# Five tiles instead of four take half their heads over the whole table; masks in groups and a tile's first stages set apart

## The diff under test

`J0` goes from 28 to 27, so tile 27 too is done in `dense()`, as the first of five. Its ranks are made where those of the other tiles of the last chunk are, and its lists (`wide_lists`) inside the last recurrence, with two of their intermediates in other banks; the separate attention of tile 26 and `heads(27)` between the recurrence and `dense()` fall away. In the memory plan `raw` and `hs4` move behind what the recurrence still uses. `weave` now gives out as many masks as the time of the operations before them has earned (one for 1.75 us, three at most saved up), where it gave out one at most. In a tile's first steps `look` moves from step 1 to 3, `last_keys` from 4 to 6, `scores` from 5 to 8, `ask` from 6 to 9; VectorE does two more masks ahead of the next tile's ranks, and reaches mask 10 instead of 7 ahead of the softmax.

```diff
@@ -33,7 +33,7 @@
 
 GH = 4
 WH = H - GH
-J0 = BP - 4
+J0 = BP - 5
 GV = 2
 STEPS = NK * NK // 128
 
@@ -237,8 +237,10 @@
         Sel = wb(4096)
         Tab = [wb(4096) for _ in range(WH)]
         EB, DG = [wb(512) for _ in range(3)], [wb(1024) for _ in range(2)]
-        KV2, simT, hs4 = [wb(1024) for _ in range(2)], [wb(512) for _ in range(2)], [wb(64) for _ in range(4)]
-        raw, zero, shift = wb(512), wb(128), wb(1)
+        KV2, simT = [wb(1024) for _ in range(2)], [wb(512) for _ in range(2)]
+        zero, shift = wb(128), wb(1)
+        wide_at[0] = max(wide_at[0], 19200 + 8704)
+        raw, hs4 = wb(512), [wb(64) for _ in range(4)]
         S17, C17, gap, grow, rz, t17 = wb(64), wb(32), wb(2 * WH), wb(2 * WH), wb(2 * H), wb(2 * WH)
         pay_r, pos_r, w_r = RB[1][:, 0:GH * NC], RB[1][:, GH * NC:GH * NC + GH * TOPK], RB[1][:, 264:264 + GV * TOPK]
         ND = BP - J0
@@ -247,7 +249,7 @@
             return hs4[i % 4] if isinstance(i, int) and i >= J0 else hs[:, k * 64:k * 64 + 64]
 
         def kvs_of(i, k):
-            return KV2[k] if isinstance(i, int) and i >= J0 - 1 else KVs
+            return KV2[k] if isinstance(i, int) and i >= J0 else KVs
 
 
         names = """const xload wld fxp fxq fxf fxs fxst swp swe cff prodd cfd base_d eload xcl s0f s0e s_rdy pinit
@@ -302,8 +304,6 @@
             with eng.Fori(3, CH - 1) as c:
                 chunk(c, plan(c), TC * c - 2)
             chunk(CH - 1, plan(CH - 1), TC * CH - 6, False)
-            attend((J0 - 2, 0), (J0, 0, 0, CH))
-            heads(J0 - 1, 1)
             dense()
 
         block = ctx.enter_context(nc.Block())
@@ -815,13 +815,13 @@
                         if q == 0:
                             pe.wait_ge(s["st_e"], n + 1)
                             turn(nxt, nxt % 2, 0, 0)
-                        if q == 1:
+                        if q == 3:
                             pe.wait_ge(s["fr_hT"], nxt + 1)
                             pe.wait_ge(s["res_d"], g)
                             if n == 0:
                                 pe.wait_ge(s["bch"], BCH * J0)
                             look()
-                        if q == 6:
+                        if q == 9:
                             pe.wait_ge(s["kt_e"], g)
                             ask()
                         if q == 28:
@@ -830,9 +830,9 @@
                             pack(nxt)
                     if q == 1 and n >= 1:
                         rows(n - 1, GH - 1)
-                    if q == 4:
+                    if q == 6:
                         last_keys(*old)
-                    if q == 5:
+                    if q == 8:
                         scores(*old)
                     for m, stage in ((19, weights_t), (20, values), (21, out_t), (22, out_proj)):
                         if q == m:
@@ -1163,6 +1163,7 @@
 
             def dense():
                 act.wait_ge(s["dcon"], 2)
+                act.wait_ge(s["h1ok"], CH)
                 weigh(J0, J0 % 2)
                 pack(J0)
                 powers_of(0)
@@ -1177,11 +1178,13 @@
                         keep_dense(n - 1)
                     if nxt < BP:
                         if q == 0:
+                            if nxt - 4 >= J0:
+                                act.wait_ge(s["res_d"], nxt - 2)
                             take(nxt, nxt % 2, nxt - (BP - TC), CH)
                             turn(nxt, nxt % 2, 0, 0)
-                        if q == 1:
+                        if q == 3:
                             look(nxt)
-                        if q == 6:
+                        if q == 9:
                             ask(nxt, nxt % 2)
                         if q == 25:
                             weigh(nxt, nxt % 2)
@@ -1191,7 +1194,7 @@
                         keep_row(n - 1, GH - 1)
                     if 2 < q < 19:
                         diagonal(n, GV, q - 3)
-                    for m, stage in ((4, keys), (14, powers), (19, weights_t), (20, values), (21, out_t), (29, root)):
+                    for m, stage in ((6, keys), (14, powers), (19, weights_t), (20, values), (21, out_t), (29, root)):
                         if q == m:
                             stage(*old)
                     if q == 25:
@@ -1329,7 +1332,10 @@
                 last.then_inc(s["cd"], 1)
                 if tile is not None and not edge:
                     meanwhile(2, 3)
-                    front_b(tile + 1, 1)
+                    if isinstance(tile, int) and tile + 1 == J0:
+                        wide_lists(J0)
+                    else:
+                        front_b(tile + 1, 1)
                 meanwhile(4)
                 held(dve, "th_e", c + 1)
                 layer_norm(lnv, htok).then_inc(s["lnv_d"], 1)
@@ -1494,10 +1500,7 @@
                 weights_of(i, k)
                 for h in range(4):
                     head_sum(i, k, h)
-                if isinstance(i, int) and i + 1 == J0:
-                    wide_lists(J0)
-                else:
-                    front_b(i + 1, 1 - k)
+                front_b(i + 1, 1 - k)
                 for h in range(4, H):
                     head_sum(i, k, h)
 
@@ -1561,11 +1564,10 @@
 
             def weave(us):
 
-                due[0] += us
-                if due[0] >= PACE:
+                due[0] = min(due[0] + us, 3 * PACE)
+                while due[0] >= PACE and woven[0] < cap[0]:
                     due[0] -= PACE
-                    if woven[0] < cap[0]:
-                        mask(woven[0])
+                    mask(woven[0])
 
             def chain(ins, us):
                 ins.then_inc(s["tch"], 1)
@@ -1576,7 +1578,7 @@
             LISTED = [*range(GH), *range(H, H + GH)]
             DENSE = [*range(GH, H), *range(H + GH, 2 * H)]
             S17v, C17v = S17.rearrange("p (r k) -> p r k", r=2 * WH), C17.rearrange("p (r k) -> p r k", r=WH)
-            payw = pay_r.rearrange("p (h c) -> p h c", h=GH)
+            places = lambda f: (FB[2][:, 0:GH * NC], FB[1][:, 128:128 + GH * TOPK]) if f == J0 else (pay_r, pos_r)
 
             def ranks(values, best_, index, listed, rest, after):
 
@@ -1608,6 +1610,7 @@
 
             def wide_candidates(f):
                 k = f % 2
+                payw = places(f)[0].rearrange("p (h c) -> p h c", h=GH)
                 V.tensor_copy(Ifv[:, 0:GH], Iv[:, 0:GH])
                 chain(V.tensor_scalar(Ifv[:, H:H + GH], Iv[:, H:H + GH], float(NK), None, ALU.mult), 0.4)
                 for dst, src, nh in ((candv, Av, H), (payw, Ifv, GH)):
@@ -1621,7 +1624,7 @@
                         o += (b - a) * m
                 chain(last, 0.0)
                 ranks(candv, Vv, posv, [*range(GH)], [*range(GH, H)], C17v)
-                V.tensor_copy(pos_r, posu[:, 0:GH * TOPK])
+                V.tensor_copy(places(f)[1], posu[:, 0:GH * TOPK])
                 chain(V.tensor_copy(best, Vv[:, :, 0]), 0.5)
                 low, nx = t17[:, 0:WH], t17[:, WH:2 * WH]
                 V.tensor_tensor(low, Av[:, GH:H, 0], S17v[:, WH:2 * WH, 0], ALU.add)
@@ -1639,9 +1642,10 @@
 
             def wide_rows(f):
                 k = f % 2
+                payw = places(f)[0].rearrange("p (h c) -> p h c", h=GH)
                 eqv = eq.rearrange("p (g c) -> p g c", c=NC)
                 e4 = eq.rearrange("p (h k c) -> p h k c", h=GH, k=TOPK)
-                chain(V.tensor_tensor(eqv, pos_r.unsqueeze(2).to_broadcast([128, 64, NC]), iota.unsqueeze(1).to_broadcast([128, 64, NC]), ALU.is_equal), 3.5)
+                chain(V.tensor_tensor(eqv, places(f)[1].unsqueeze(2).to_broadcast([128, 64, NC]), iota.unsqueeze(1).to_broadcast([128, 64, NC]), ALU.is_equal), 3.5)
                 chain(V.tensor_tensor(e4, e4, payw.unsqueeze(2).to_broadcast([128, GH, TOPK, NC]), ALU.mult), 3.5)
                 chain(V.tensor_reduce(pick[:, 0:64], eqv, AX.X, ALU.add), 3.5)
                 V.tensor_tensor(rowidx[:, k * 128:k * 128 + 64], pick[:, 0:64], rowbase[:, 0:64], ALU.add).then_inc(s["idx"], 1)
@@ -1710,9 +1714,10 @@
                     rd = rz[:, k * H + GH:k * H + H]
                     chain(V.tensor_tensor(rd, rd, grow[:, k * WH:k * WH + WH], ALU.mult), 0.4)
                     dve.sem_inc(s["rzr"], 1)
+                    upto(t0 + 5)
                     if g + 1 < BP:
                         wide_ranks(g + 1)
-                    upto(t0 + 7)
+                    upto(t0 + 10)
                     softmax(g - 1)
                     upto(t0 + 17)
                     cap[0] = t0 + 21
@@ -1768,10 +1773,9 @@
                         nc.gpsimd.indirect_dma_start(KV[:, (h % 4) * 2048 + j * 128:(h % 4) * 2048 + j * 128 + 128], None, T["kvtab"],
                                                      bass.IndirectOffsetOnAxis(ap=rowidx[:, n:n + 1], axis=0)).then_inc(slot[h % 4], 16)
             tile(0, 0)
-            with pool.Fori(0, J0 // 2 - 1) as ii:
+            with pool.Fori(0, (J0 - 1) // 2) as ii:
                 for k in range(2):
                     tile(2 * ii + k + 1, 1 - k)
```

(1 more changed line is left out.)

## The program it belongs to

```python
sim = jnp.einsum('pbnhd,pkhd->pbnhk', q, pk_keys)
scores, idx = jax.lax.top_k(sim, PK_TOPK)                       # 2 x 8 heads x 64 keys -> 16
score = (scores[0][..., :, None] + scores[1][..., None, :]).reshape(b, n, HEADS, 256)
final_scores, pk_idx = jax.lax.top_k(score, FINAL_TOPK)
final_indices = jnp.take_along_axis(index, pk_idx, axis=-1)
kv_scores = jax.nn.softmax(final_scores, axis=-1)
k = jnp.einsum('bnhk,bnhkd->bnhd', kv_scores, keys_table[ind])   # rows of a 32768 x 64 table
v = jnp.einsum('bnhk,bnhkd->bnhd', kv_scores, values_table[ind])
...
out = causal_attention(q, k, v) @ Wo
```

## Baseline

| | |
|---|---|
| time, median of 3 | 5678.92 us (5652.65 to 5679.68) |
| profiled execution | 5659.01 us, span 5657.2 us |
| busy share of the span | TensorE 70%, VectorE 60%, ScalarE 32%, GpSimd 65% |
| chain that ended last, by engine | GpSimd 33%, TensorE 26%, VectorE 18%, issue 16%, DMA 4% |
| stretch 3000 to 4000 us, busy of 1000 | TensorE 689, VectorE 689, GpSimd 757 (791 instructions), granted clock 0.77 |
| stretch 5100 to 5200 us, busy of 100 | TensorE 5.5, VectorE 71.8, GpSimd 75.6, granted clock 0.50 |
| stretch 5400 to 5500 us, busy of 100 | TensorE 79.5, VectorE 73.7, ScalarE 40.4, GpSimd 55.5, granted clock 0.90 |

### One profiled run, no edit

How to read it: one execution, slowest core, us unless ns; L and a number is a source line. 1 busy time by engine, 2 the same in 40 slices (tenths; PEclk the granted TensorE clock), 3 DMA queues, 4 the chain that set the end, 5 groups by cost and what they waited for, 6 DMA issues and landing times.

```text
span 5657.2 us, 79062 instructions
## 1 busy us (share of the span) xinstructions
PE 3964.6 (70%) x27010; PEld 3355.8 (59%) x27010; DVE 3398.6 (60%) x8726; ACT 1838.5 (32%) x4530; POOL 3667.9 (65%) x3846
## 2 busy tenths in 40 slices
PE   7885688766875887657776777657786686721887
PEld 6774677655764776546665666546675576610565
DVE  0003654677268766576667766577666766586775
ACT  3431343223431443223332333223342333200434
POOL 0000677667567777777777777777777777777654
PEclk8886788777887887778777878868887788755998
DMA  3211333333333233333333243333333233232111
GB/s 111 66 61 52 103 113 112 104 94 108 104 106 104 73 109 107 104 105 113 113 113 105 62 114 109 108 105 113 113 86 104 85 113 113 74 126 53 43 43 31
DMA packets 292406, 534.02 MB, mean 94 GB/s; under 512 B 158448, under 2 KB 217728, under 8 KB 284080
## 3 DMA queue, kind: packets, MB, share of 16 engines
q0 software_dynamic: 122880, 251.90, 17.4%
q1 hardware_dynamic: 169136, 277.09, 15.0%
HBM read 475.61 MB, written 53.10 MB: 93 GB/s over the span
## 4 chain that ended last, share of the span: by engine, by line
POOL 33%; PE 26%; DVE 18%; issue 16%; DMA 4%; ACT 2%; SPq 0%; DVEq 0%; POOLq 0%; ACTq 0%
POOL arena L1768 33%; PE bank L472 4%; PE bank L541 4%; PE bank L499 3%; DVE arena L1487 3%; PE bank L572 2%; PE bank L587 2%; ACT arena L868 2%; PE bank L770 2%; PE bank L781 1%; DMA modes_mixed<-arena 1%; DVE arena L1372 1%; DVE arena L1381 1%; DVE arena L1375 1%; DVE arena L1489 1%
## 5 line engine op out<-in xcount | busy, mean ns | idle before, releaser
L1768 POOL DMA_INDIRECT arena<-in_kvtab,arena x3584 | 3425.0, 956 | 1790.5 <-issue 1091.0
L868 ACT ACTIVATE arena<-bank 128x512 f32<-128x512 f32 (+11 forms) x3652 | 1389.8, 419 | 2931.7 <-PE bank L472 769.1
L472 PE MATMUL bank<-arena 128*64 128x48 f32 x9216 | 814.2, 272 | 45.3 <-ACT arena L868 40.2
L472 PEld LDWEIGHTS bank<-arena 128*64 128x64 f32 x9216 | 796.6, 166 | 82.7 <-issue 82.2
L1489 DVE TENSOR_REDUCE arena<-arena 128x128 f32<-128x2048 f32 x224 | 820.7, 3664 | 33.0 <-DVE arena L1487 0.5
L1487 DVE TENSOR_TENSOR arena<-arena,bank 128x2048 f32<-128x2048 f32 x224 | 511.0, 2281 | 528.0 <-DMA arena<-in_kvtab,arena 518.6
L541 PE MATMUL bank<-arena 96*128 96x256 f32 x2048 | 511.5, 398 | 50.6 <-DVE arena L1250 36.5
L868 ACT ACTIVATE arena<-arena 128x128 f32<-128x128 f32 (+6 forms) x468 | 267.1, 606 | 642.7 <-DVE arena L1275 444.3
L541 PEld LDWEIGHTS bank<-arena 96*128 96x128 f32 x2048 | 391.7, 199 | 120.5 <-DVE arena L1250 30.1
L587 PE MATMUL bank<-arena 128*128 128x48 f32 x3072 | 439.5, 314 | 0.0
L587 PEld LDWEIGHTS bank<-arena 128*128 128x128 f32 x3072 | 437.5, 232 | 0.0
(11 more groups left out here) (220 smaller groups left out, 4875.3 us busy)
## 6 DMA issues: line engine op xcount, KB each, us to landing
arena<-in_fwt SPq DMA_DIRECT2D x32, 4608.0 KB
arena<-in_kvtab,arena POOLq DMA_INDIRECT x3840
modes_mixed<-arena SPq DMA_DIRECT2D x192, 192.0 KB
arena<-modes_mixed SPq DMA_DIRECT2D x96, 384.0 KB
modes_relu<-arena SPq DMA_DIRECT2D x48, 288.0 KB, 2.6
arena<-modes_relu SPq DMA_DIRECT2D x48, 288.0 KB
arena<-in_kvwide SPq DMA_DIRECT2D x4, 2048.0 KB, 17.4
arena<-in_w1bd SPq DMA_DIRECT2D x32, 128.0 KB
```

What stands on the lines that cost most here:

```text
L472: last = mm(mixed[64 * g:64 * g + 64, k2, :, y:y + 3], Wv[:, (4 * f + k) * K2 + y, :], Sv[:, 4 * f + k, :, :, y].unsqueeze(2).to_broadcast ...
L868: return A_(o, i, f, **kw)
L1768: nc.gpsimd.indirect_dma_start(KV[:, (h % 4) * 2048 + j * 128:(h % 4) * 2048 + j * 128 + 128], None, T["kvtab"], bass.IndirectOffsetOnAxis ...
```

## Forecast, written ahead of the run

After the last recurrence, GpSimd's gathers for tile 27 and then the four dense tiles were taken to set the end. Moving tile 27 (-33 us) and masks with spread stages (-27 us) sum to -60 us, 5619 us; range 5583 to 5652 us.

## Measured

About level: a run takes 0.37% less time than it did.

| | before | after |
|---|---|---|
| time, median | 5664.73 us (5652.65 to 5679.68, 7 runs) | 5650.75 us (5637.0 to 5651.41, 7 runs) |
| ratio, 95% interval | | 0.9963, 0.995 to 0.9977 |
| profiled execution, span | 5657.2 us | 5649.6 us |

The change is faster by 0.4% by the ratio, whose interval is 13 to 28 us of 5665; by the medians it is 14 us. Forecast were 60 us. The profiled executions differ by 7.6 us.

What follows compares the result with a forecast made beforehand.

Steps and rivals of the forecast that it cites:

- what masks in groups do: In the dense tiles: two masks behind each 3.4 us operation, with first stages spread, give back 5 or 6 us a tile.
- TensorE's waiting for masks: In two dense tiles: the score matmul waited 48.2 us for masks, 24 us a tile, about a quarter of it recoverable.
- the strongest way to the other side: Dense tiles: grouped masks wait for exponentials, delaying VectorE's lists and sums; 8 us a tile, 40 over five, ending about 5686 us.
- the move of tile 27: After the last recurrence: tile 27 made dense, products start 138 us earlier, one more tile costs 105 us, worth about 33 us.
- The last table: Between last recurrence and dense stage: the only thing left in the gap, landing within about 17 us.
- The moved first stages: In the dense tiles: spreading the first stages, together with two masks behind an operation, gives 27 us over five tiles.

## Review

### Why the prediction was wrong

**The step that failed: what masks in groups do.** The prediction took TensorE's waiting for masks, 24 us a tile, as something that two masks behind each long operation would partly give back, 5 or 6 us a tile, 27 us over five. The waiting was 19 us a tile (38.5 in two whole tiles before the change), and it grew to 27 (54.5 in two). In fact the groups lengthened each dense tile: from one tile's row lists to the next's took 104.7 us before and 112.6 us after. With one mask at most behind an operation, all else as changed, it took 106.2 us and the kernel was at 0.9927 of the time before (0.9905 to 0.995); with the tile's move alone 105.4 us and 0.993 (0.9903 to 0.9956). So the main cause of the small gain is shown: grouping costs 6 to 7 us a tile and 25 to 26 us over the dense stage (from its first product to the end), and it took back the larger part of a gain of about 40 us. With the first stages where they were, the stage takes 566.4 us with groups and 540.3 without; with them moved, 566.4 and 541.2.

**Why groups cost.** Two buffers of scores and three of exponentials let two masks be ready at a time. A further one needs a score matmul and an exponential that start only behind the masks before it, so VectorE stands for it, 1.2 to 2.7 us at a time where three masks follow a pair, and the operations behind slip. In two tiles such standing came to 57.4 us against 40.9 before, with the busy time of every engine equal within 1 us. The Trainium skill says in PSUM — Partial Sum Buffer, Engine vs sequencer instructions, that VectorE's queue is strictly first in, first out; the trace agrees, in that the softmax's reciprocal and product, which need no mask, started only at 5480 us, behind three masks that had been waited for since 5472.7. The second cost is the allowance, the most masks that a tile may have had at a given place: masks given out early reach its 30 ahead of the three list operations of 3.5 us, which then run with no mask between, 18.6 us from mask to mask where there had been two in the middle. Saving up two masks' worth of time instead of three took 3.7 us off the tile, keeping masks for the list operations 4.4, both together 6.9, where one mask at most took off 6.4. How the cost divides between the standing and the used-up allowance isn't shown, as each of the two edits lessened both: the standing fell to 48.5 and 48.2 us in two tiles, and the 18.6 us stretch without a mask to 15.0 us and to pieces of 8.4 at most, though with kept masks the stretch ahead of it grew to 19.9.

**Why TensorE's waits misled.** TensorE's wait for masks counts how long TensorE has too little to do, not how late a mask was given out. VectorE was itself standing 20 us a tile for exponentials, so each waited for the other in turns; a mask given earlier in the program, with nothing ready to mask, moves a wait from TensorE to VectorE and delays what comes behind. The prediction named this as the strongest way to the other side, 8 us a tile and 40 us over five, and gave it too little weight. The 8 us were near to the 7.8 measured in two tiles, but the 40 were too many. Against the kernel in which the tile's move stood alone, the changed kernel's dense stage took 7.6 us more up to its first row lists and 21.6 over the three periods behind them, but the rest, in which no lists are made for a next tile, took 3.1 less (124.3 against 127.4): 26 us in all. So the groups did not eat the whole of the move's gain, and the kernel stayed a little faster.

**What held: the move of tile 27.** It was put at -33 us: the dense stage 138 us earlier, one more tile of 105 us. The stage began 141.9 us earlier in the changed kernel, and moved alone the tile was worth 0.7%, some 40 us of 5669 (25 to 55 by the interval). There the stage began 151.0 us earlier and lasted 108.2 us longer. The last table cost 9.4 us on the chain of the changed kernel, within the 17 us taken as its bound.

**The moved first stages**, counted into the same 27 us, gave nothing: 106.2 against 105.4 us a tile with single masks, 112.6 in both cases with groups.

**What the runs leave open:** the 8.6 us by which the changed kernel's profiled execution came later to the table loads; among executions of kernels that are nearly alike up to there this start varied by 27 us, so it isn't put down to the change.

### What to carry to other kernels

Work woven between other work in one in-order queue should be given out when its input is there, one piece at a time, and never deeper than the buffers that feed it: a group one deeper than those stops the whole queue. Here a tile took 112.6 us with three masks saved up, 108.9 with two, and 106.2 with one at most. Where the weaving has an allowance for a stretch, keep some of it for the longest operations, as a schedule that gives out earlier has spent it before them. When each of two engines waits for the other, test the period with each rule alone before counting either wait as a gain, and count a wait over whole periods, as a stretch that begins within one can take in its longest wait once too often (48.2 us against 38.5 here).

### What the hardware showed that was not expected

The start of the table loads in the last recurrence was at 4968.7 us before and 4977.3 us in the changed kernel; 4975.0 with single masks, 4980.8 with the old stages, 4971.4 with the move alone, 4979.5 with the kept masks, 4954.1 with two saved up and 4980.1 with both. That is a spread of 27 us in the part in which all are nearly alike, more than the measured gain; no run here looked for its cause. The periods of the dense tiles, by contrast, agree within 0.7 us from tile to tile of one execution in six of the eight kernels; they differ by 1.4 us in the kernel before and by 2.0 with kept masks. The granted clock over two dense tiles was 0.91 before and 0.86 in the changed kernel, with TensorE's longest stand 8.7 and 13.8 us; with single masks it was 0.90. The two score matmuls right behind the long stand ran at the lower level in both kernels: granted clock 0.50, and 2.07 and 2.08 us for the two, where a pair at the full level took 1.0 to 1.1. TensorE's busy time in two tiles is within 0.6 us in both all the same, so the lower clock is not what the tiles lost.
